# A gather ring of 32 rows handed over in two groups of 16 instead of four of 8, with ScalarE's copies gathered ahead of its fill

## The chip, the cores and the metric

The kernel runs on one core of a Trainium2 chip. Its time is the device time of one execution in microseconds; the median of several executions is compared. The core's engines work side by side and meet at semaphores: TensorE (PE, with its weight loads PEld), VectorE (DVE), ScalarE (ACT), GpSimd (POOL) and SyncE (SP), beside 16 DMA engines.

## The reference

A graph network on 6250 nodes of 256 features with 100 000 edges, sorted by destination: a two-layer GNN, a mixture of experts, a second GNN with edge weights, and a feed-forward block on the larger half of the nodes. What matters here are the sums over edges, which stand in it three times:

```python
neigh = x[col]                                             # twice, in the first GNN
agg = jax.ops.segment_sum(neigh, row, num_segments=n)
...
gathered = edge_weight[:, None] * node_states[edge_src]    # once, in the second GNN
aggregate = jax.ops.segment_sum(gathered, edge_dst, num_segments=n)
updated = node_states @ W_self.T + b_self + aggregate @ W_msg.T + b_msg
```

The first GNN also divides by the number of edges of a node, which the kernel gets as a 257th column of ones.

## The kernel before

The kernel is a row of stages, each closed before the next begins. First the edges are sorted into a table of 832 chunks (`NCH`) of 128 edges, each chunk with edges into one tile of 128 nodes only (49 tiles, `NT`). `sum_over_edges` then runs three times, as sum0, sum1 (unweighted, 257 columns) and sum2 (weighted, 256 columns); dense GNN stages follow each.

One call of `sum_over_edges` works like this. `got` is a ring of 32 rows (`SU`), a row being one chunk: 128 gathered node vectors. It is used in 26 rounds (`STEPE`), and is handed over in `GROUPS` groups of `EU` rows, four of 8.

- ScalarE (`fill`, L713) copies the row numbers of one group's chunks from `edge_row` to `row_slot` once TensorE has used that group up (`s_sum`, a count of products of four rows), and counts up the group's `s_rows[h]`.
- GpSimd waits for `s_rows[h]` through `gate` (a wait and an increment), then issues the group's indirect DMAs one by one (L751), each of which brings 128 vectors of 1 KB into one row of the ring and counts on `s_got[h]`.
- TensorE waits for all DMAs of a group, and then multiplies each row by its one-hot matrix (L769), four rows to a turn `k` (`HALF` = 4), eight turns to a round (`PER` = 8). Turns use two halves of PSUM by turns, so turn k waits until VectorE has added turn k-2 (`s_added`).
- VectorE adds the four results of a turn to the tiles' sums (L834), and builds the one-hot matrices of the turn four turns on (`build`, L800: a comparison; in sum2 also L805: times the edge weight). Four turns of one-hot matrices are held.

So the order within each engine is the order of the program; the engines are held together by semaphores alone.

In sum2 two tiles' own rows per round are multiplied by `W_self` on the side (`owns` is 2 for 24 rounds, then 1, then 0). For own row q of a round, ScalarE copies it to `own_row` (L723), TensorE transposes it behind the fourth row of the half of the round (L777), ScalarE copies the transpose (`own_flip`, L731), TensorE multiplies it behind the twelfth row of that half (L787, L789), and ScalarE writes the product over the node rows (L735). Before the change ScalarE does the first two copies around the fill of group 2q, and the last behind the fill of group 2q+1.

Of the kernel before, what the change touches and what calls it, by code (L numbers as in the profile page):

```python
# [16 lines left out]
ACT = mybir.ActivationFunctionType  # L17
# [9 lines left out]
D = 256  # L27
# [6 lines left out]
EC = 784  # L34
EROWS = E // EC
ETAIL = E - EROWS * EC
EU = 8
GROUPS = 4
SU = GROUPS * EU
HALF, QUARTERS = 4, 4  # L40
NCH = -(-((E + NT * (P - 1)) // P) // SU) * SU
# [55 lines left out]
def gate(eng, sem, value, passed):  # L97


    eng.wait_ge(sem, value)  # L100
    eng.sem_inc(passed, 1)
# [438 lines left out]
def flat(ap):  # L540
    return ap.rearrange("p a d -> p (a d)")
# [118 lines left out]
def sum_over_edges(p, source, order, weighted, own=None):  # L660
# [3 lines left out]
    nc = p.nc  # L664
    with ExitStack() as ctx:
# [10 lines left out]
        else:  # L676
            banks = [p.ps(f"sums{i}", [P, 512], ctx) for i in range(8)]
            sums = [[banks[half * HALF + j][:, 0:cols] for j in range(HALF)] for half in range(2)]
        s = lambda name: p.sem(name, ctx)
        s_rows = [s(f"s_rows{h}") for h in range(GROUPS)]  # L680
        s_got = [s(f"s_got{h}") for h in range(GROUPS)]

        s_added = [s(f"s_added{j}") for j in range(HALF)]
        s_filled, s_ready, s_built, s_onehot, s_sum = (
            s("s_filled"), s("s_ready"), s("s_built"), s("s_onehot"), s("s_sum"))
        if own is not None:
            own_rhs, own_biases = own
            own_row, own_flip = p.sb("own_row", [P, 2, D], F32, ctx), p.sb("own_flip", [P, 2, D], F32, ctx)
            own_bias = p.weight1[0:1, 0:D]
            ps_flip = [p.ps(f"own_ps_flip{q}", [P, 512], ctx) for q in range(2)]  # L690
            ps_own = [p.ps(f"own_ps{q}", [P, 512], ctx) for q in range(2)]
            s_put, s_flip, s_copied, s_own, s_taken, s_kept = (
                s("own_" + x) for x in ("s_put", "s_flip", "s_copied", "s_own", "s_taken", "s_kept"))
        block = ctx.enter_context(nc.Block())
        STEPE = NCH // SU
        PER = SU // HALF
        assert STEPE > NT // 2

        def over_steps(eng, step):

            if own is None:
                with eng.Fori(0, STEPE) as i:
                    step(i, 0)
            else:
                with eng.Fori(0, NT // 2) as i:
                    step(i, 2)
                for i in range(NT // 2, STEPE):
                    step(i, NT % 2 if i == NT // 2 else 0)

        @block.scalar  # L710
        def _(act):
            def fill(h, c0):
                nc.scalar.activation(row_slot[:, h * EU:(h + 1) * EU], p.edge_row[:, bass.ds(c0, EU)],  # L713
                                     ACT.Copy).then_inc(s_rows[h], 1)
            for h in range(GROUPS):
                fill(h, h * EU)

            def step(i, owns):
                for h in range(GROUPS):
                    q = h // 2  # L720
                    if h % 2 == 0 and q < owns:

                        nc.scalar.activation(own_row[:, q, :], flat(p.xb[:, bass.ds(2 * i + q, 1), :]),  # L723
                                             ACT.Copy).then_inc(s_put, 1)

                    act.wait_ge(s_sum, PER * i + 2 * h + 2)
                    fill(h, SU * i + SU + h * EU)
                    if q < owns:
                        if h % 2 == 0:
                            act.wait_ge(s_flip, 2 * i + q + 1)  # L730
                            nc.scalar.activation(own_flip[:, q, :], ps_flip[q][:, 0:D], ACT.Copy).then_inc(s_copied, 1)  # L731
                        else:

                            gate(act, s_own, 2 * i + q + 1, s_taken)
                            nc.scalar.activation(flat(p.xb[:, bass.ds(2 * i + q, 1), :]), ps_own[q][:, 0:D],  # L735
                                                 ACT.Copy).then_inc(s_kept, 1)

            over_steps(act, step)
            if own is not None:
                act.wait_ge(s_kept, NT)  # L740

        @block.gpsimd
        def _(pool):
            if not weighted:
                pool.wait_ge(s_ready, 1)
            with pool.Fori(0, STEPE) as i:
                for h in range(GROUPS):

                    gate(pool, s_rows[h], i + 1, s_filled)
                    for u in range(h * EU, (h + 1) * EU):  # L750
                        pool.indirect_dma_start(  # L751
# [3 lines left out]
        @block.tensor  # L755
        def _(pe):

            pe.wait_ge(s_ready, 1)

            def step(i, owns):  # L760
                for k in range(PER):
                    if k % 2 == 0:
                        pe.wait_ge(s_got[k // 2], 16 * EU * i + 16 * EU)
                    pe.wait_ge(s_onehot, PER * i + k + 1)

                    pe.wait_ge(s_added[HALF - 1], PER * i + k + 1)
                    for j in range(HALF):
                        n = k * HALF + j
                        mm = nc.tensor.matmul(sums[k % 2][j], onehot[:, (k % QUARTERS) * HALF + j, :], got[:, n, :],  # L769
                                              start=True, stop=True)  # L770
                        q = n // (SU // 2)
                        if n % (SU // 2) == 3 and q < owns:

                            mm.then_inc(s_sum, 1)
                            pe.wait_ge(s_put, 2 * i + q + 1)
                            for kb in range(KB):
                                last = nc.tensor.transpose(ps_flip[q][:, kb * P:(kb + 1) * P],  # L777
                                                           own_row[:, q, kb * P:(kb + 1) * P], p.ident[:])
                            last.then_inc(s_flip, 1)
                        elif j == HALF - 1:  # L780
                            mm.then_inc(s_sum, 1)
                        if n % (SU // 2) == 11 and q < owns:


                            pe.wait_ge(s_copied, 2 * i + q + 1)
                            for kb in range(KB):
                                nc.tensor.matmul(ps_own[q][:, 0:D], own_flip[:, q, kb * P:(kb + 1) * P],  # L787
                                                 own_rhs[kb], start=(kb == 0), stop=False)
                            nc.tensor.matmul(ps_own[q][:, 0:D], p.ones[0:1, :], own_bias[:], start=False,  # L789
                                             stop=True).then_inc(s_own, 1)  # L790

            over_steps(pe, step)

        @block.vector
# [1004 lines left out]
```

## Time and profile before

| what | us |
|---|---|
| median of 3 runs (lowest, highest) | 6428.04 (6422.06, 6429.55) |
| the profiled execution, and its span | 6429.23, 6427.5 |
| GpSimd busy | 4260.0 (66%) |
| TensorE products busy | 3487.3 (54%) |
| VectorE busy | 3084.6 (48%) |
| ScalarE busy | 835.2 (13%) |

Shares are of the whole span, over stages with different limits, so the stage has to be looked at by itself. Instructions stand by line: L751 is the gather, L769 the product with a one-hot matrix, L834 the add, L800 and L805 the build, L713 the fill. "Idle before" is the time that the engine stood still just ahead of an instruction, with what ended it behind the arrow; "issue" means that nothing that the profile shows ended it. In the timeline each line is a start, a duration, and the instruction; several instructions of one kind in a row are merged into one line (x4, x16), with the stretch that they cover. A product of two float32 matrices is two MATMUL instructions here. The granted clock of TensorE (PEclk) is 1.00 at 2.4 GHz and 0.50 at 1.2 GHz.

### The profile page before, as it was taken

The page shows a single profiled execution, that of the slowest core. Times are in us where ns is not written, and L with a number is a line of the kernel's source. Part 1 is how long each engine was busy: PE and PEld are TensorE (multiplying, and loading weights), DVE is VectorE, ACT ScalarE, POOL GpSimd, SP SyncE. Part 2 cuts the span into 40 slices and gives each one's busy share as a digit, 9 for nine tenths or more (in the row PEclk, how much of TensorE's full clock was granted, in tenths as well). Part 3 has the DMA queues.
Part 4 walks back from the last instruction along what each step waited for, and adds up shares of the span by engine and source line. Part 5 has one row for each costly group of instructions (what it writes and reads, how often), then busy time and mean ns, then how long its engine had stood idle before and what let it go on. Part 6 is the DMA issues. An engine that isn't in the chain of part 4 may idle for free. (4 is left out here: it accounts for less than half of the span.)

```text
span 6427.5 us, 65016 instructions
## 1 busy us (share of the span) xinstructions
PE 3487.3 (54%) x13002; PEld 2705.3 (42%) x13002; DVE 3084.6 (48%) x7641; ACT 835.2 (13%) x2249; POOL 4260.0 (66%) x4989
## 2 busy tenths in 40 slices
PE   0047406555556255555553299997046566654474
PEld 0023204444445144444433188886034444443363
DVE  6999714444446444444476111110455555558413
ACT  0036400000001100000022022221010000002211
POOL 0778767777776777777763777777757777770213
PEclk9999757777777577777775599998567877877587
DMA  4000213333332233333330355554343333342013
GB/s 176 0 1 0 50 29 103 102 102 103 102 103 45 88 102 102 102 103 102 102 50 23 117 189 182 182 187 126 114 127 100 100 99 100 99 97 51 12 48 96
DMA packets 344464, 597.17 MB, mean 93 GB/s; under 512 B 105694, under 2 KB 217986, under 8 KB 344406
## 3 DMA queue, kind: packets, MB, share of 16 engines
q0 software_dynamic: 173120, 363.72, 20.9%
q1 hardware_dynamic: 170198, 231.80, 11.2%
q10 hardware_dynamic: 1088, 1.05, 0.1%
q14 instruction: 42, 0.34, 0.0%
q8 instruction: 16, 0.26, 0.0%
HBM read 509.38 MB, written 90.15 MB: 93 GB/s over the span
## 5 line engine op out<-in xcount | busy, mean ns | idle before, releaser
L769 PE MATMUL sum_sums<-sum_got,sum_onehot 128*128 128x257 f32 (+1 forms) x4992 | 1826.2, 540 | 1886.0 <-DMA sum_got<-xn,sum_row_slot 1289.3
L769 PEld LDWEIGHTS sum_sums<-sum_got,sum_onehot 128*128 128x128 f32 x4992 | 1362.2, 282 | 2312.9 <-issue 1513.1
L751 POOL DMA_INDIRECT sum_got<-xn,sum_row_slot x1664 | 1656.0, 995 | 561.0 <-issue 522.0
L834 DVE TENSOR_TENSOR acc<-acc,sum_sums 128x257 f32 (+1 forms) x2496 | 1053.9, 422 | 1658.0 <-PE sum_sums L769 1389.5
L751 POOL DMA_INDIRECT sum_got<-h,sum_row_slot x832 | 810.8, 975 | 264.7 <-issue 253.1
L978 POOL DMA_INDIRECT table<-moe_sc_rec,moe_sc_addr x588 | 573.7, 976 | 207.4 <-issue 201.9
L978 POOL DMA_INDIRECT table<-sort_sc_rec,sort_sc_addr x441 | 531.3, 1205 | 151.0 <-issue 145.4
L713 ACT ACTIVATE sum_row_slot<-edge_row 128x8 int32 (+1 forms) x324 | 66.6, 208 | 3393.4 <-PE sum_sums L769 3171.7
L109 POOL MEMSET idle<- 1x2 f32 x8 | 0.7, 89 | 689.7 <-ACTq L1255 364.0
L800 DVE TENSOR_TENSOR sum_onehot<-iota,edge_local 128x512 f32<-128x512 f32 x636 | 435.6, 686 | 36.7 <-PEq L1753 36.6
L1489 PE MATMUL moe_f_ps_h<-moe_f_xT,xb 128*128 128x256 f32 x1792 | 397.9, 380 | 6.4 <-DMA xb<-in_L_ffn_W 6.4
L1500 PE MATMUL moe_f_ps_y<-xb,moe_f_hT 128*128 128x256 f32 x1792 | 396.0, 379 | 0.0
L1489 PEld LDWEIGHTS moe_f_ps_h<-moe_f_xT,xb 128*128 128x128 f32 x1792 | 341.8, 191 | 53.6 <-issue 6.8
L1500 PEld LDWEIGHTS moe_f_ps_y<-xb,moe_f_hT 128*128 128x128 f32 x1792 | 336.2, 190 | 43.4
L295 PE MATMUL sort_placed<-acc 128*128 128x416 f16 x1380 | 263.0, 343 | 130.9 <-DVE acc L360 50.0
L1514 ACT ACTIVATE moe_f_hT<-moe_f_ps_h,moe_b 128x256 f32<-128x256 f32 x448 | 212.0, 473 | 578.1 <-PE moe_f_ps_h L1489 577.5
L240 ACT ACTIVATE acc<-acc,edge_row 128x128 f16<-128x128 f16 x686 | 219.6, 390 | 500.5 <-DVE acc L340 500.3
L1526 DVE TENSOR_SCALAR moe_f_xT<-moe_f_ps_x,ln_g,ln_b 128x256 f32<-128x256 f32 x112 | 55.8, 540 | 398.6 <-PE moe_f_ps_x L1474 398.6
L978 POOL DMA_INDIRECT table<-gnn_sc_rec,gnn_sc_addr x196 | 202.2, 1032 | 66.9 <-issue 55.9
L295 PEld LDWEIGHTS sort_placed<-acc 128*128 128x128 f16 x1380 | 122.5, 98 | 271.5 <-ACT acc L240 137.4
L1545 DVE TENSOR_TENSOR moe_f_y<-moe_f_ps_y,moe_b 128x256 f32<-128x256 f32 x112 | 42.3, 420 | 340.6 <-PE moe_f_ps_y L1500 340.6
L408 DVE TENSOR_TENSOR_SCAN acc<-sort_ones_row,sort_b3start,sort_mask 128x343 f32<-128x343 bf16 (+2 forms) x196 | 201.3, 1027 | 3.5
(405 smaller groups left out, 3770.4 us busy)
## 6 DMA issues: line engine op xcount, KB each, us to landing
xb<-in_L_ffn_W SPq DMA_DIRECT2D x112, 1024.0 KB, 7.8
sum_got<-xn,sum_row_slot POOLq DMA_INDIRECT x1664, 2.8
moe_in<-acc SPq DMA_DIRECT2D x28, 512.0 KB
moe_f_xin<-moe_in SPq DMA_DIRECT2D x56, 256.0 KB
moe_out<-moe_f_y SPq DMA_DIRECT2D x56, 256.0 KB
sum_got<-h,sum_row_slot POOLq DMA_INDIRECT x832, 2.8
xn<-xb SPq DMA_DIRECT2D x14, 896.0 KB
table<-moe_sc_rec,moe_sc_addr POOLq DMA_INDIRECT x588
```

Source lines behind the costliest of these rows:

```text
L240: nc.scalar.activation(hot[:, j, NCH + part * P:NCH + (part + 1) * P], hot[:, j, NCH + 2 * P:NCH + 3 * P], ACT.Copy, scale=value[:, bass.d ...
L295: mm = nc.tensor.matmul(placed[part][:, half, 0:NCH // 2], hot[:, slot, NCH + part * P:NCH + (part + 1) * P], hot[:, slot, half * (NCH // ...
L408: c.done(nc.vector.tensor_tensor_scan(rank[:, u % 2, part], ones_row[:, part], mask[:, u % 3, part], start, ALU.mult, ALU.add))
L713: nc.scalar.activation(row_slot[:, h * EU:(h + 1) * EU], p.edge_row[:, bass.ds(c0, EU)], ACT.Copy).then_inc(s_rows[h], 1)
L751: pool.indirect_dma_start(got[:, u, 0:D], None, source, bass.IndirectOffsetOnAxis(ap=row_slot[:, u:u + 1], axis=0)).then_inc(s_got[h], 16)
L769: mm = nc.tensor.matmul(sums[k % 2][j], onehot[:, (k % QUARTERS) * HALF + j, :], got[:, n, :], start=True, stop=True)
L800: ins = nc.vector.tensor_tensor(out, number, local, ALU.is_equal)
L834: nc.vector.tensor_tensor(a, a, sums[k % 2][j], ALU.add).then_inc(s_added[j], 1)
L978: pool.indirect_dma_start(self.table, bass.IndirectOffsetOnAxis(ap=self.addr[:, u:u + 1], axis=0), self.rec[:, u, :], None, bounds_check=P ...
L1489: mm = nc.tensor.matmul(ps_h[j % 4][:, 0:FT], w1[:, wk, kb, j * P:(j + 1) * P], xT[:, kb, :], start=(kb == 0), stop=(kb == KB - 1))
L1500: mm = nc.tensor.matmul(ps_y[blk][:, 0:D], hT[:, k, j, blk * P:(blk + 1) * P], w2[:, wk, j, :], start=(j == 0), stop=(j == HB - 1))
L1514: nc.scalar.activation(hT[:, k, j, :], ps_h[j % 4][:, 0:FT], func, bias=bias).then_inc(s_act, 1)
```

## The change

The ring keeps its 32 rows, but is handed over in two groups of 16: two semaphores for row numbers and two for arrivals instead of four each, fills of 16 row numbers, and a wait of TensorE for 16 gathers at a time. The sizes of turns, the number of gathers, products, adds and builds stay. In sum2, ScalarE does all three copies of own row h in front of the wait for the products of half h and of its fill.

```diff
--- before.py
+++ after.py
@@ -34,8 +34,8 @@
 EC = 784
 EROWS = E // EC
 ETAIL = E - EROWS * EC
-EU = 8
-GROUPS = 4
+EU = 16
+GROUPS = 2
 SU = GROUPS * EU
 HALF, QUARTERS = 4, 4
 NCH = -(-((E + NT * (P - 1)) // P) // SU) * SU
@@ -717,23 +717,19 @@
 
             def step(i, owns):
                 for h in range(GROUPS):
-                    q = h // 2
-                    if h % 2 == 0 and q < owns:
-
-                        nc.scalar.activation(own_row[:, q, :], flat(p.xb[:, bass.ds(2 * i + q, 1), :]),
+                    if h < owns:
+
+                        nc.scalar.activation(own_row[:, h, :], flat(p.xb[:, bass.ds(2 * i + h, 1), :]),
                                              ACT.Copy).then_inc(s_put, 1)
-
-                    act.wait_ge(s_sum, PER * i + 2 * h + 2)
+                        act.wait_ge(s_flip, 2 * i + h + 1)
+                        nc.scalar.activation(own_flip[:, h, :], ps_flip[h][:, 0:D], ACT.Copy).then_inc(s_copied, 1)
+
+                        gate(act, s_own, 2 * i + h + 1, s_taken)
+                        nc.scalar.activation(flat(p.xb[:, bass.ds(2 * i + h, 1), :]), ps_own[h][:, 0:D],
+                                             ACT.Copy).then_inc(s_kept, 1)
+
+                    act.wait_ge(s_sum, PER * i + PER // GROUPS * (h + 1))
                     fill(h, SU * i + SU + h * EU)
-                    if q < owns:
-                        if h % 2 == 0:
-                            act.wait_ge(s_flip, 2 * i + q + 1)
-                            nc.scalar.activation(own_flip[:, q, :], ps_flip[q][:, 0:D], ACT.Copy).then_inc(s_copied, 1)
-                        else:
-
-                            gate(act, s_own, 2 * i + q + 1, s_taken)
-                            nc.scalar.activation(flat(p.xb[:, bass.ds(2 * i + q, 1), :]), ps_own[q][:, 0:D],
-                                                 ACT.Copy).then_inc(s_kept, 1)
 
             over_steps(act, step)
             if own is not None:
@@ -759,8 +755,8 @@
 
             def step(i, owns):
                 for k in range(PER):
-                    if k % 2 == 0:
-                        pe.wait_ge(s_got[k // 2], 16 * EU * i + 16 * EU)
+                    if k % (PER // GROUPS) == 0:
+                        pe.wait_ge(s_got[k // (PER // GROUPS)], 16 * EU * i + 16 * EU)
                     pe.wait_ge(s_onehot, PER * i + k + 1)
 
                     pe.wait_ge(s_added[HALF - 1], PER * i + k + 1)
```

## Rows read from the trace of the kernel before

**Rows 1.** Groups by line: name, shapes, count, busy us, mean ns, idle before

```profile
L769 PE MATMUL sum_sums<-sum_got,sum_onehot 128*128 128x257 f32 (+1 forms) x4992 | 1826.2, 540 | 1886.0 <-DMA sum_got<-xn,sum_row_slot 1289.3 <-DMA sum_got<-h,sum_row_slot 517.4 <-DVE sum_onehot L800 53.3
```

**Rows 2.** L751 alone: duration in ns min/median/max; idle before it, times, by releaser

```profile
L751 POOL DMA_INDIRECT sum_got<-xn,sum_row_slot x1664: 940/946/1462, 933.0 to 5795.7; - x185
...
  issue: 775.1, 2494
  ACT sum_row_slot L713: 50.5, 2
```

**Rows 3.** L751 by stage: stretch, length, POOL busy (count), clock, DMA share, GB/s

```profile
932.90:1996.80 1063.90, 810.63 (x832) 0.73 0.36 102
2175.60:3239.60 1064.00, 810.79 (x832) 0.73 0.37 102
4698.10:5796.70 1098.60, 845.37 (x832) 0.79 0.36 99
```

**Rows 4.** Timeline in sum0, a burst of TensorE that starts at 1240.89

```profile
1238.01 0.94 POOL L751 DMA_INDIRECT sum_got<-xn,sum_row_slot  x1 [0.30 <-issue]
...
1239.26 0.94 POOL L751 DMA_INDIRECT sum_got<-xn,sum_row_slot  x1 [0.30 <-issue]
...
1240.89 5.23 PE L769 MATMUL sum_sums<-sum_got,sum_onehot 128*128 128x257 f32 x16 [3.14 <-DVE sum_onehot L800]
...
1246.65 0.69 DVE L800 TENSOR_TENSOR sum_onehot<-iota,edge_local 128x512 f32<-128x512 f32 x1
1246.84 1.32 POOL L751 DMA_INDIRECT sum_got<-xn,sum_row_slot  x1 [0.30 <-issue]
...
1249.71 1.07 POOL L751 DMA_INDIRECT sum_got<-xn,sum_row_slot  x1 [0.30 <-issue]
```

**Rows 5.** Timeline in sum0, the burst after it, from 1251.45

```profile
1251.45 6.76 PE L769 MATMUL sum_sums<-sum_got,sum_onehot 128*128 128x257 f32 x16 [5.32 <-DMA sum_got<-xn,sum_row_slot]
...
1257.35 0.95 POOL L751 DMA_INDIRECT sum_got<-xn,sum_row_slot  x1 [0.30 <-issue]
1257.48 0.68 DVE L800 TENSOR_TENSOR sum_onehot<-iota,edge_local 128x512 f32<-128x512 f32 x1
```

**Rows 6.** Stretches of both bursts, all engines; columns: busy (count) of PE, PEld, DVE, ACT, POOL

```profile
1244.00:1250.80 6.80, 2.12 (x10) 1.52 (x8) 4.49 (x10) 0.21 (x1) 5.26 (x6) 1.00 0.32 98
...
1251.50:1257.60 6.10, 6.10 (x15) 4.81 (x16) 1.73 (x5) 0.00 (x0) 4.58 (x6) 0.50 0.36 107
```

**Rows 7.** Timeline in sum2: three bursts with own rows on the side

```profile
4858.63 3.65 PE L769 MATMUL sum_sums<-sum_got,sum_onehot 128*128 128x256 f32 x8 [3.43 <-DMA sum_got<-xn,sum_row_slot]
...
4862.52 2.11 DVE L834 TENSOR_TENSOR acc<-acc,sum_sums 128x256 f32 x4 [3.56 <-PE sum_sums L769]
...
4865.66 1.21 POOL L751 DMA_INDIRECT sum_got<-xn,sum_row_slot  x1 [0.30 <-issue]
...
4868.43 1.07 POOL L751 DMA_INDIRECT sum_got<-xn,sum_row_slot  x1 [0.30 <-issue]
...
4871.92 1.05 PEld L787 LDWEIGHTS sum_own_ps<-wT,sum_own_flip 128*128 128x128 f32 x4
...
4873.93 1.99 PE L769 MATMUL sum_sums<-sum_got,sum_onehot 128*128 128x256 f32 x8
...
4905.66 1.45 POOL L751 DMA_INDIRECT sum_got<-xn,sum_row_slot  x1 [0.30 <-issue]
...
4909.91 1.45 POOL L751 DMA_INDIRECT sum_got<-xn,sum_row_slot  x1 [0.30 <-issue]
```

**Rows 8.** Timeline: VectorE's adds in the last burst of sum0 and of sum2

```profile
2012.42 2.12 DVE L834 TENSOR_TENSOR acc<-acc,sum_sums 128x257 f32 x4 [7.03 <-PE sum_sums L769]
...
2015.06 2.12 DVE L834 TENSOR_TENSOR acc<-acc,sum_sums 128x257 f32 x4
...
5811.05 2.11 DVE L834 TENSOR_TENSOR acc<-acc,sum_sums 128x256 f32 x4 [6.10 <-PE sum_sums L769]
...
5814.50 2.10 DVE L834 TENSOR_TENSOR acc<-acc,sum_sums 128x256 f32 x4
```

## The prediction

> **What bounds the kernel now.** I read the groups by line first, then GpSimd's gather line alone, then its busy time by stage, and last the timeline of single rounds. The three stages that sum over edges issue 832 gathers each, and in all three GpSimd is the engine that never rests. The reader is to see in [rows 1] that TensorE's products of these stages wait mostly for the gathers' DMAs (1289.3 and 517.4 us), and in [rows 2] that GpSimd's own gaps ahead of a gather are nearly all "issue", 775.1 us over 2494 of them, 0.3 us each, with only two waits for ScalarE's fill, at the start of stages. So the ring never runs empty of free rows: a free row is always there before GpSimd wants it. The pace is a gather's own 0.946 us (the median in [rows 2]) and the 0.30 us gap, 1.25 us, and what comes on top.
>
> What comes on top is seen by stage in [rows 3]: 810.63, 810.79 and 845.37 us for 832 gathers, where 832 x 0.946 would be 787.1. The surplus is 23.6, 23.7 and 58.3 us, 105.6 in all. Its cause is in [rows 4]: VectorE builds a one-hot matrix from 1246.65 to 1247.34, and the gather that starts within it, at 1246.84, takes 1.32 instead of 0.95; the next build, a turn of 2.64 us later at 1249.29 ([rows 8] has the turn), catches the 1.07 at 1249.71. In [rows 5] the gather at 1257.35 starts just ahead of the build at 1257.48 and takes 0.95. So a gather pays when its start falls into a build, and not otherwise.
>
> **The change, part by part.** Time is worked out against the profiled run, 6429.23 us (span 6427.5 and 1.7 around it); the median of the three runs is 1.2 us lower, which I take off at the end.
>
> 1. Fewer hand-overs. Per 32 rows two gates of GpSimd go (3 stages x 26 rounds x 2 = 156), as do two small fills of ScalarE and two of TensorE's waits. In [rows 4] 1238.01 is the eighth gather of a group (TensorE's burst starts on it), so the gather at 1239.26 is the first behind a gate: its gap is 0.30, as inside a group. The gates are worth 0. Bound: if each were worth a whole gap, 156 x 0.30 = 47 us gained; nothing says so.
>
> 2. The ring turns over in halves. GpSimd may start on a half when TensorE has done all of it in the round before. TensorE's burst starts 2.88 us after the last gather's start (1238.01 to 1240.89, [rows 4]). Eight rows take 5.23 there and 6.76 in [rows 5]; sixteen at the slower pace are 13.5 us. With 0.4 us for the fill, the half is free 16.8 us after its last gather started; GpSimd has 16 gathers of the other half to issue and comes back after 17 x 1.25 = 21.2 us. Cover: 4.4 us. Cost 0; a burst longer than 17.9 us would use the cover up.
>
> 3. ScalarE's copies ahead of the fill (third sum only). The fill now stands behind the wait for the transposes, the copy of them, the wait for the own product and the copy into the node rows. Who waits for that is GpSimd's next use of the half. In [rows 7] a burst starts at 4858.63; the first four adds run 4862.52 to 4864.63, 3.9 to 6.0 us after it. The third four products reuse that PSUM half, so they start no earlier than 6.0 and take 1.99 at full clock (the row at 4873.93). The own product takes from 4871.92 to 4873.93, 2.0 us, so it is done at 10.0, and ScalarE's 0.4 us copy at 10.4. The last four products run then, to 12.0. ScalarE is free 1.6 us before the fill's own condition comes. Cost 0; without that cover the fill would be late, and the 4 us of step 2 would still hide it.
>
> 4. The tail of each stage. TensorE now waits for 16 gathers where it waited for 8, and what stands behind that wait at the end of a stage is the whole last half: four products of four rows instead of two, with VectorE's adds and builds behind each. The last gather lands when it did, and the next stage starts only when VectorE is through. In the last burst of the first sum VectorE's turns are 2.64 us apart (2012.42 to 2015.06, [rows 8]), in the third 3.45 (5811.05 to 5814.50), since it builds and weights there. TensorE keeps ahead of that once its clock is up. So two more turns cost 2 x 2.64, 2 x 2.64 and 2 x 3.45: 5.3 + 5.3 + 6.9 = 17.5 us, on the path in full. Bounds: 2 x 3.38 = 6.8 us for each unweighted stage if TensorE stays at half clock (half of the 6.76 in [rows 5]), so 17.5 to 20.5.
>
> 5. The surplus. The number of builds stays; where they fall changes. Now two builds follow a burst's start, then there will be four. Bursts come in two kinds, [rows 4 to 6]. In the early kind the clock is at 1.00 from 1244.00 on, 3.1 us after the start, and the first build catches the seventh gather behind the group's last (0.37), the second one more (0.12 to 0.13). In the late kind the clock stays at 0.50 for 6.1 us and the first build begins 0.13 after that gather started: nothing. Turns are 2.64 apart and two gathers 2.50, so after a caught gather each further build catches one again for 0.13. A burst of 16 rows then costs 0.37 + 3 x 0.13 = 0.76 in the early kind and at most 2 x 0.13 = 0.26 in the late one, none at least. Now it is 23.6 / 52 = 0.46 per 16 rows, between them; kinds alternate, as a delayed gather also moves the next burst. I keep that mean for the first two sums: 0, with the ends 52 x (0.76 - 0.46) = +16 and 52 x (0 - 0.46) = -24 us for each.
> In the third sum two builds follow one another in each turn, so nearly every turn catches a gather. Its turns of 3.45 against three gathers of 3.75 make short and long catches alternate: 0.26 and 0.12 in one burst, 0.50 and 0.50 in another [rows 7]. Now it is 58.3 / 52 = 1.12 per 16, so 0.56 per 8, and with 0.38 and 1.00 as the two kinds 29% are of the dear one. With four turns I continue the alternation: 0.26 + 0.12 + 0.50 + 0.14 = 1.02 and 0.50 + 0.50 + 0.14 + 0.50 = 1.64; at 29% the mean is 1.20, that is 52 x 0.08 = +4 us. Ends: 52 x (1.02 - 1.12) = -5 and 52 x (1.64 - 1.12) = +27.
>
> The Trainium skill has a rule on this in SBUF — State Buffer, section "SBUF: two separate sides": VectorE and GpSimd share a port pair, whichever instruction starts first holds it for its whole length and the other blocks. The long gathers of [rows 4] agree; the pair in [rows 5] does not, as the build starts inside the gather and takes its usual 0.68. Taken at its word, the rule prices builds by their number, which stays: step 5 would be 0, and the sum 17.5.
>
> The sum: 0 + 0 + 0 + 17.5 + 4 = +21.5; 6429.2 + 21.5 - 1.2 = 6449.5, so 6450 us.
>
> **The rivals.**
> A, not slower: the surplus falls. With four turns in one burst all builds lie between two last gathers, so no delay of an earlier burst shifts the seventh gather any more; if then every burst is of the late kind, the price is 52 x (0.26 - 0.46) x 2 = -21 and -5 in the third sum, -26 in all, against +17.5: 6428 - 8 = 6420. It decides when the first build begins more than 8.75 us (seven gathers) after a half's last gather. For it: the late kind is common and misses by only 0.13. Against it: a burst with no catch brings the next one forward, which leads back into the early kind.
> B, dearer: all bursts early. 16 + 16 + 27 = +59 beside the tails, 6428 + 76 = 6504. Against it the same alternation.
> C, the ring becomes the bound: GpSimd waits for fills. It takes bursts of over 17.9 us; step 2 gives 13.5, with 2.0 for the own product 15.5. If the third sum's bursts came to 20 us, 52 x 2.1 = 109 us, 6559 us with the rest.
> D, the gates had a price that the gaps don't show: -47, so 6403.
> That the copies do not move as said can't change the time as long as step 3's cover holds.
>
> **How the numbers follow.** The forecast, 6441 to 6466, has 0.58; A 0.20 (6405 to 6441); B 0.10; C 0.06; D 0.06. About 0.2% of the time, 13 us, is what a measurement of this kernel tells from no change: under 6415 is faster, over 6441 slower. Slower: nearly all of the forecast less its lower edge, B and C, 0.72. Same: most of A and that edge, 0.20. Faster: D and the deep end of A, 0.08. The range 6421 to 6485 leaves out C, D, the lower third of A and B's upper half, some 0.2.
>
> **What would show it.** Step 1: gaps of 0.30 at the ends of halves. Step 2 and 3: no wait of a gather for ScalarE's fill beyond the stages' starts; bursts of 11 to 14 us. Step 4: last burst of each stage with four turns, and the next stage beginning 17 to 20 us later in sum over the three, counted from the last gather. Step 5: gathers' busy time of the three stages near 811, 811 and 850. The prediction is wrong if that busy time moves by more than 20 us in sum, or if GpSimd's gaps hold waits for the fill.

## The result, and the profile after

| | before | after |
|---|---|---|
| median of the runs measured together, us | 6426.68 (8 runs) | 6460.96 (8 runs, 6459.4 to 6464.4) |
| profiled execution, us | 6429.23 | 6463.66 |

The ratio is 1.0055, 95% interval 1.0044 to 1.0065: 0.55% slower, 34 us. Three quantities of the sums over edges carry all of it, and each is read in the same way in every kernel below: the gathers' busy time (their line by stage), the gaps between the gathers of one sum (832 gathers have 831 gaps), and the tail (from the end of a sum's last gather to the end of VectorE's last add, from the timeline). The gaps and tails are my sums over the instructions of the trace.

| three sums together, us | before | after | moved |
|---|---|---|---|
| gathers busy | 2466.8 | 2440.6 | -26.2 |
| gaps between gathers | 759.3 | 802.2 | +42.9 |
| tails | 61.68 | 80.14 | +18.5 |
| sum | | | +35.2 (profiled executions: +34.4) |

First the gather's line by stage, the answer to [rows 3]; columns are stretch, length, GpSimd's busy time (count), granted clock, DMA share, GB/s. The code has moved up by four lines: the gather is L747, the product L765, the add L830, the builds L796 and L801.

```profile
932.20:1998.30 1066.10, 798.50 (x832) 0.74 0.36 102
2183.50:3247.50 1064.00, 796.20 (x832) 0.74 0.37 102
4711.30:5824.80 1113.50, 845.91 (x832) 0.75 0.36 97
```

The unweighted sums hold 12.1 and 14.6 us less of lengthened gathers than in [rows 3], the third 0.5 more. Yet the sums are no shorter. Why is seen in the same line alone, the answer to [rows 2]:

```profile
L747 POOL DMA_INDIRECT sum_got<-xn,sum_row_slot x1664: 940/946/1463, 932.3 to 5823.7; - x185
...
  issue: 797.0, 2476
  ACT sum_row_slot L713: 71.5, 20
```

The median gather is the same 0.946 us, but "issue" and the gaps put down to the fill come to 868.5 us against 825.6: the 42.9 us. Of the 18 more gaps put down to the fill, 17 lie inside the third sum and last 0.30 or 0.31 us like any other gap; the other stands ahead of a sum. So none is a wait that the change brought. The number of gaps is the same, so a few of them must be long. The view of GpSimd's waits gives the longest (the last column):

```profile
POOL sum_got L747 <- issue: 797.0, 2476, 2.4
```

The timeline shows one, in the first sum:

```profile
1073.83 0.94 POOL L747 DMA_INDIRECT sum_got<-xn,sum_row_slot  x1 [0.30 <-issue]
1075.08 0.95 POOL L747 DMA_INDIRECT sum_got<-xn,sum_row_slot  x1 [0.30 <-issue]
...
1078.32 0.94 POOL L747 DMA_INDIRECT sum_got<-xn,sum_row_slot  x1 [2.29 <-issue]
```

The reader is to see an engine that stands still for 2.29 us and is held by nothing that the profile names. Counting from 0, the gather at 1075.08 is number 112 of its sum. There are seven such stops in each sum, behind gathers 112, 224, 336, 448, 560, 672 and 784, each of 2.28 to 2.39 us: 21 stops x 2.04 us above the usual gap = 42.9 us. In the kernel before, no gap between two gathers of a sum is over 0.45 us. What ends a stop is seen in the trace's records of the arrival semaphores. A gather has landed when the last of its 16 counts has arrived there. GpSimd goes on 1.80 us after the landing of gather 111 (or 223, 335 and so on), the last gather of the half before; this holds for all 21 stops to within 0.001 us. From the landing of the newest gather it is anything from 0.42 to 0.62 us. So a stop is timed from the landing that completes the other half.

TensorE's products in the groups by line, the answer to [rows 1] with the same columns:

```profile
L765 PE MATMUL sum_sums<-sum_got,sum_onehot 128*128 128x257 f32 (+1 forms) x4992 | 1544.5, 470 | 2218.0 <-DMA sum_got<-xn,sum_row_slot 1486.6 <-DMA sum_got<-h,sum_row_slot 617.8 <-DVE acc L830 112.3
```

TensorE does the same products in less time (470 ns for 540 each) and waits longer for the gathers' DMAs. It was not the bound before and is not now.

The end of the first and of the third sum, the answer to [rows 8]: the last half of the ring now has four turns behind one wait.

```profile
1997.29 0.95 POOL L747 DMA_INDIRECT sum_got<-xn,sum_row_slot  x1 [0.30 <-issue]
...
2010.27 6.00 PE L765 MATMUL sum_sums<-sum_got,sum_onehot 128*128 128x257 f32 x16 [15.21 <-DMA sum_got<-xn,sum_row_slot]
2014.26 2.12 DVE L830 TENSOR_TENSOR acc<-acc,sum_sums 128x257 f32 x4 [15.47 <-PE sum_sums L765]
...
2016.90 2.12 DVE L830 TENSOR_TENSOR acc<-acc,sum_sums 128x257 f32 x4
...
2022.17 2.12 DVE L830 TENSOR_TENSOR acc<-acc,sum_sums 128x257 f32 x4
...
5846.14 2.10 DVE L830 TENSOR_TENSOR acc<-acc,sum_sums 128x256 f32 x4
...
5849.58 2.10 DVE L830 TENSOR_TENSOR acc<-acc,sum_sums 128x256 f32 x4
```

From 1998.24, where the last gather ends, to 2024.29, the end of the last add, are 26.1 us, against 20.4 before. The turns are still 2.64 and 3.44 us apart.

Two bursts in the first sum, the answer to [rows 4] and [rows 5], one of the late kind and one that stands across the stop:

```profile
1062.39 0.95 POOL L747 DMA_INDIRECT sum_got<-xn,sum_row_slot  x1 [0.30 <-issue]
1062.61 0.68 DVE L796 TENSOR_TENSOR sum_onehot<-iota,edge_local 128x512 f32<-128x512 f32 x1
...
1070.79 0.68 DVE L796 TENSOR_TENSOR sum_onehot<-iota,edge_local 128x512 f32<-128x512 f32 x1
1071.21 1.08 POOL L747 DMA_INDIRECT sum_got<-xn,sum_row_slot  x1 [0.30 <-issue]
...
1082.07 0.95 POOL L747 DMA_INDIRECT sum_got<-xn,sum_row_slot  x1 [0.30 <-issue]
1082.42 0.68 DVE L796 TENSOR_TENSOR sum_onehot<-iota,edge_local 128x512 f32<-128x512 f32 x1
...
1085.05 0.68 DVE L796 TENSOR_TENSOR sum_onehot<-iota,edge_local 128x512 f32<-128x512 f32 x1
...
1085.82 0.95 POOL L747 DMA_INDIRECT sum_got<-xn,sum_row_slot  x1 [0.30 <-issue]
```

The first burst starts at 1056.57 and the second at 1076.75. Their clocks, all engines by stretch, the answer to [rows 6]:

```profile
1056.60:1062.50 5.90, 5.90 (x14) 4.70 (x15) 1.50 (x4) 0.00 (x0) 4.38 (x6) 0.50 0.37 107
...
1079.70:1082.60 2.90, 2.19 (x10) 1.56 (x9) 1.79 (x5) 0.00 (x0) 2.29 (x3) 1.00 0.36 102
```

A gather still pays only when it starts within a build. Over the whole trace, 477 gathers before and 436 after start within a build; the others take 0.96 us at most. The 625 and 706 builds that start within a gather take 0.69 us in the median, like the rest. The first burst is at 0.50 for 5.9 us, and its first build misses. The second has its full clock 3 us after its start and by its clock would be a dear one, but behind the stop the gathers stand 2 us further on, and its first builds catch none.

### The profile page after: what moved, and what is told of

Its sections match the earlier page's. It is cut to its first block and busy times, and to the rows that moved or that the text cites. A ratio compares the mean times of both kernels' runs of the same rounds, so it can differ in the third digit from the quotient of the medians.

```text
span 6461.9 us, 64394 instructions
## 1 busy us (share of the span) xinstructions
PE 3188.6 (49%) x13002; PEld 2484.4 (38%) x13002; DVE 3060.4 (47%) x7641; ACT 814.2 (13%) x2087; POOL 4233.9 (66%) x4989
## 5 line engine op out<-in xcount | busy, mean ns | idle before, releaser
L765 PE MATMUL sum_sums<-sum_got,sum_onehot 128*128 128x257 f32 (+1 forms) x4992 | 1544.5, 470 | 2218.0 <-DMA sum_got<-xn,sum_row_slot 1486.6
L765 PEld LDWEIGHTS sum_sums<-sum_got,sum_onehot 128*128 128x128 f32 x4992 | 1159.0, 241 | 2579.2 <-issue 2322.2
L747 POOL DMA_INDIRECT sum_got<-xn,sum_row_slot x1664 | 1644.4, 988 | 589.5 <-issue 529.6
L830 DVE TENSOR_TENSOR acc<-acc,sum_sums 128x257 f32 (+1 forms) x2496 | 1052.3, 422 | 1716.9 <-PE sum_sums L765 1448.6
L747 POOL DMA_INDIRECT sum_got<-h,sum_row_slot x832 | 796.2, 957 | 279.0 <-issue 267.4
L796 DVE TENSOR_TENSOR sum_onehot<-iota,edge_local 128x512 f32<-128x512 f32 x636 | 435.0, 685 | 38.0 <-PEq L1749 37.8
L713 ACT ACTIVATE sum_row_slot<-edge_row 128x16 int32 (+1 forms) x162 | 34.6, 216 | 2529.4 <-PE sum_sums L765 2306.6
```

The lines of the kernel that those rows point to most:

```text
L747: pool.indirect_dma_start(got[:, u, 0:D], None, source, bass.IndirectOffsetOnAxis(ap=row_slot[:, u:u + 1], axis=0)).then_inc(s_got[h], 16)
L796: ins = nc.vector.tensor_tensor(out, number, local, ALU.is_equal)
L830: nc.vector.tensor_tensor(a, a, sums[k % 2][j], ALU.add).then_inc(s_added[j], 1)
```

## The experiments

Each ratio is taken against runs of the kernel before on the same chip. The medians come from several chips, so the ratios are what compares. The table is for looking up; the columns in the middle are the three sums together, as above.

| kernel | arrival semaphores | median us | ratio (95%) | gathers busy | gaps | stops | tails |
|---|---|---|---|---|---|---|---|
| before | 4 of 8 | 6426.68 | 1 | 2466.8 | 759.3 | 0 | 61.7 |
| after | 2 of 16 | 6460.96 | 1.0055 (1.0044, 1.0065) | 2440.6 | 802.2 | 21 | 80.1 |
| 1 four arrivals | 4 of 8 | 6432.41 | 1.0013 (1.0004, 1.0022) | 2449.8 | 759.3 | 0 | 79.6 |
| 2 two arrivals | 2 of 16 | 6459.04 | 1.0055 (1.0041, 1.0069) | 2442.0 | 802.5 | 21 | 78.8 |
| 3 copies first | 4 of 8 | 6424.54 | 1.0002 (0.9993, 1.0011) | 2461.9 | 759.3 | 0 | 62.5 |
| 4 two gates | 4 of 8 | 6425.03 | 1.0002 (0.9993, 1.0011) | 2470.1 | 759.6 | 0 | 61.9 |
| 5 three arrivals | 16, 8, 8 | 6445.04 | 1.0022 (1.0012, 1.0031) | 2465.4 | 759.9 | 0 | 79.6 |
| 6 by turns | 4 of 8 | 6444.37 | 1.0025 (1.0014, 1.0036) | 2464.8 | 760.0 | 0 | 78.8 |
| 7 two of eight | 2 of 8 | 6446.08 | 1.0031 (1.0018, 1.0045) | 2442.4 | 814.8 | 21 | 55.5 |
| 8 ScalarE builds | 4 of 8 | 6321.55 | 0.9840 (0.9826, 0.9853) | 2360.5 | 759.5 | 0 | 63.4 |
| 9 change, ScalarE builds | 2 of 16 | 6437.77 | 1.0021 (1.0011, 1.0030) | 2362.2 | 860.3 | see below | 76.6 |
| 10 eight groups | 8 of 4 | 6407.00 | 0.9970 (0.9960, 0.9981) | 2457.4 | 759.7 | 0 | 52.3 |
| 11 eight groups, ScalarE builds | 8 of 4 | 6311.84 | 0.9827 (0.9814, 0.9841) | 2358.8 | 759.2 | 0 | 55.5 |

**1. Where do the stops come from?** My theory: from the arrival semaphores, two of 16 where there were four of 8. The rival: from the fills and gates of 16. The changed kernel with four arrival semaphores; TensorE waits for two of them at the start of a half.

```diff
-                            ...row_slot[:, u:u + 1], axis=0)).then_inc(s_got[h], 16)
+                            ...row_slot[:, u:u + 1], axis=0)).then_inc(s_got[u // 8], 16)
-                        pe.wait_ge(s_got[k // (PER // GROUPS)], 16 * EU * i + 16 * EU)
+                        for h in range(k // 2, k // 2 + 2):
+                            pe.wait_ge(s_got[h], 16 * 8 * i + 16 * 8)
```

> The changed kernel, but the gathers count on four arrival semaphores of 8 rows again; TensorE waits for two of them at the start of a half, GpSimd keeps its two gates. Theory R (GpSimd's 21 stops of 2.3 us, one behind every 112 gathers of a sum, hang on how many gathers share an arrival semaphore): the stops go, 0.30 us gaps throughout. Rival G (they hang on the gates or fills, two per round instead of four): the 21 stops stay, time within 0.2% of the changed kernel, 6461 us. If the stops go, two cases for the time: with the surplus of the gathers unmoved at 79 us, 21 x 2.04 = 43 us less than the changed kernel, 6418; with the mean spacing of gathers in the first two sums held at 1.28 us (it was 1.279 before and 1.282 and 1.279 after, stops included), the surplus comes back there and only the third sum gains, 14 us, 6447.

GpSimd's waits:

```profile
POOL sum_got L747 <- issue: 754.1, 2476, 0.3
```

No stop: "issue" has fallen by 42.9 us from the 797.0 of the changed kernel, in the same 2476 gaps. The tails stay (79.6), and the gathers' busy time goes back up a little, by 9.2 us. So the stops hang on the arrival semaphores, and the fills and gates have no part in them. The time, 6432 us, lies between the two cases given, 6418 and 6447: the lengthened gathers came back in part.

**2. Is that all of the change?** The kernel before, with its four gates and fills and its order on ScalarE, and only the arrivals and TensorE's wait as in the change.

```diff
-                            ...row_slot[:, u:u + 1], axis=0)).then_inc(s_got[h], 16)
+                            ...row_slot[:, u:u + 1], axis=0)).then_inc(s_got[h // 2], 16)
-                    if k % 2 == 0:
-                        pe.wait_ge(s_got[k // 2], 16 * EU * i + 16 * EU)
+                    if k % 4 == 0:
+                        pe.wait_ge(s_got[k // 4], 16 * 16 * i + 16 * 16)
```

> The kernel before, but the gathers of 16 rows count on one arrival semaphore (two in all) and TensorE waits for 16; the four gates of GpSimd and the four fills of 8 stay, ScalarE's order too. Theory R: GpSimd stops for 2.3 us behind every 112 gathers, 21 times, the tails grow by 18.5 us as in the change, and the time is that of the changed kernel within 0.2%, 6450 to 6472 us. Rival G: no stops; tails alone, 6427 + 18 = 6445 us or less, if the surplus falls as well.

The source view of its gather:

```profile
  issue: 801.4, 2439
  ACT sum_row_slot L713: 67.0, 57
```

868.4 us, as after the change (868.5), 21 stops, and the same ratio of 1.0055. This part alone, semaphores and TensorE's wait together, is the whole loss.

**3 and 4. The other parts alone.** ScalarE's copies in front of the fill in the kernel before (3), and the fills, gates and ScalarE order of the change with TensorE still waiting for 8 gathers at a time on four semaphores (4).

```diff
-                    act.wait_ge(s_sum, PER * i + 2 * h + 2)
-                    fill(h, SU * i + SU + h * EU)
...
+                    act.wait_ge(s_sum, PER * i + 2 * h + 2)
+                    fill(h, SU * i + SU + h * EU)
```

Kernel 4, against the changed kernel (beside the four semaphores of 1):

```diff
-                    if k % (PER // GROUPS) == 0:
-                        pe.wait_ge(s_got[k // (PER // GROUPS)], 16 * EU * i + 16 * EU)
+                    if k % 2 == 0:
+                        pe.wait_ge(s_got[k // 2], 16 * 8 * i + 16 * 8)
```

> The kernel before with the second part of the change alone: four groups of 8, ScalarE's copies for own rows in front of the fill of their group. Both theories: no difference, 6427 us within 0.2%; the fill is hidden by 24 rows of the ring. If the order of the copies had a part in the 34 us, up to 10 us would be seen in the third sum.

> The changed kernel's gates and fills alone: two groups of 16 row numbers, two gates of GpSimd per round, ScalarE's copies in front; but four arrival semaphores of 8 and TensorE starting on 8 rows, as before the change. The theory that gates and fills are worth nothing: 6425 us within 0.2%, tails as before, no stops. If 156 gates fewer were worth a gap each, 47 us less.

Both 1.0002 (0.9993 to 1.0011). Neither the copies nor the 156 gates less are worth anything that can be measured: gaps 759.3 and 759.6 us.

**5 and 6. How many semaphores, or how many gathers on each?** In the changed kernel, 16 gathers in a row share a semaphore. Theory L blames that; theory N the number of semaphores in turn; a rival E says that what helps is a semaphore that is complete early. Kernel 5 gives the first half one semaphore of 16 and the second half two of 8; kernel 6 counts the even and the odd gathers of each half. As in 1, TensorE waits at the start of a half for all the semaphores of that half.

```diff
-    ...row_slot[:, u:u + 1], axis=0)).then_inc(s_got[h], 16)
+    ...row_slot[:, u:u + 1], axis=0)).then_inc(s_got[(0, 0, 1, 2)[u // 8]], 16)
```

```diff
-    ...row_slot[:, u:u + 1], axis=0)).then_inc(s_got[h], 16)
+    ...row_slot[:, u:u + 1], axis=0)).then_inc(s_got[2 * h + u % 2], 16)
```

> The changed kernel, with its first half of the ring on one arrival semaphore of 16 gathers and its second half on two of 8. In the changed kernel GpSimd stops for 2.3 to 2.4 us behind the gathers 112, 224, 336 and so on of a sum (counted from 0), each the first of a half: 112, 336, 560 and 784 of the second half, 224, 448 and 672 of the first. Theory L (a stop belongs to the half whose gathers share one semaphore): stops only where the half just begun, or the half just left, is the first one: three in a sum (behind 224, 448, 672) or four (behind 112, 336, 560, 784); gap sum 259.2 or 261.3 us a sum against 267.4 and 253.1; 9 or 12 stops in all, 19 to 25 us above the kernel with four arrival semaphores (1.0013 of the time before), so 6443 to 6457 us depending on how much of the surplus comes back. Theory N (the number of semaphores in turn decides, and three is too few): seven stops in each sum as in the changed kernel, 6459 us. Theory N with three enough: no stop, 6432 us.

> The changed kernel with two arrival semaphores for each half, which count the even and the odd gathers of it (8 each), where the kernel with four arrival semaphores and no stops had the first eight on one and the last eight on the other. TensorE waits for both at the start of a half, so everything else is the changed kernel. Theory N or a theory of the count on one semaphore (four semaphores with 8 gathers each are enough): no stops, gap sum 253.1 us in each sum, 6432 us as with four arrivals in blocks. Rival E (what helps is a semaphore that is complete early, before the half is at its end; here both are complete only with the last two gathers, so nothing is complete earlier than in the changed kernel): seven stops of 2.3 us in each sum, gap sum 267.4, 6459 us.

GpSimd's waits in 5, and in 6:

```profile
POOL sum_got L747 <- issue: 756.0, 2480, 0.3
```

```profile
POOL sum_got L747 <- issue: 756.3, 2481, 0.3
```

No stops in either. L falls: half of the ring still has 16 gathers on one semaphore, and nothing stops. E falls as well: in 6 both semaphores are complete only with the last two gathers. What is left is N, with three enough. The times, 6445 and 6444 us, are above the 6432 given for no stops: the gathers' busy time is 15 us higher than in 1.

**7. Two semaphores of 8.** If the number alone decides, two must stop GpSimd even when each counts 8. In the kernel before, groups 0 and 2 share one semaphore and 1 and 3 the other; so that the counts stay clear, a group is filled only when the one two ahead is used up.

```diff
-                    fill(h, SU * i + SU + h * EU)
+                    fill((h + 2) % GROUPS, SU * i + (h + 2) * EU)
-                            ...row_slot[:, u:u + 1], axis=0)).then_inc(s_got[h], 16)
+                            ...row_slot[:, u:u + 1], axis=0)).then_inc(s_got[h % 2], 16)
-                        pe.wait_ge(s_got[k // 2], 16 * EU * i + 16 * EU)
+                        pe.wait_ge(s_got[k // 2 % 2], 16 * EU * (2 * i + k // 4 + 1))
```

> The kernel before with two arrival semaphores, each counting every second group of 8 (groups 0 and 2 on one, 1 and 3 on the other), TensorE still waiting for 8 rows at a time. So that the counts stay unambiguous, ScalarE fills a group's row numbers only when the group two ahead of it has been used, so at most two groups are under way: the ring is as deep as one of 16 rows. That costs waits of GpSimd for the fill where a burst ends late (a burst of 6.76 us that starts 2.9 us behind a group's last gather ends 9.7 us behind it, and the fill takes 0.4 more; eight gathers and gaps take 10.0), up to about 0.5 us at each of 104 groups of a sum; the total time is therefore no measure here, the single gaps are. Theory N2 (the stops come with two arrival semaphores in turn, whatever they count): gaps of 1 to 2.4 us that end on nothing the profile shows, seven in a sum, behind gathers 112, 224 and so on. Theory S16 (they come with 16 gathers on each of the semaphores under way): no such gap, only the waits for the fill.

Its timeline at the same place:

```profile
1075.53 0.95 POOL L751 DMA_INDIRECT sum_got<-xn,sum_row_slot  x1 [0.30 <-issue]
1078.85 0.94 POOL L751 DMA_INDIRECT sum_got<-xn,sum_row_slot  x1 [2.37 <-issue]
```

The stops are back, seven in each sum, at the same gathers, of 1.84 to 3.02 us. Each again ends 1.80 us after the landing of the last gather of the group before, while the distance from the newest landing goes from 0.01 to 1.16 us. So for these gathers it is the number: with two semaphores in turn there are stops, with three, four or eight none, whether a semaphore counts 4, 8 or 16 gathers. The kernel's gaps also hold waits for late fills; the longest is 4.04 us, near the end of a sum, where about 0.5 was expected. Its time measures nothing here.

That number is not the whole condition for other transfers. The scatters of the sort, which count on seven semaphores of seven, have one such gap behind their transfer 112 too, in every kernel here. Before the change:

```profile
352.31 0.97 POOL L978 DMA_INDIRECT table<-sort_sc_rec,sort_sc_addr  x1 [1.41 <-issue]
```

**8. Is it VectorE's builds that lengthen the gathers?** The kernel before with the builds on ScalarE: the difference of node number and position, its absolute value, then 1 less that, cut off at 0; in the third sum times the weight.

```diff
+    nc.scalar.activation(onehot[:, k * HALF + j, :], p.iota[:], ACT.Abs,
+                         bias=p.edge_local[:, bass.ds(c + j, 1)], scale=-1.0).then_inc(s_built, 1)
...
+    ins = nc.scalar.activation(out, out, ACT.Relu, bias=p.ones[:, 0:1], scale=-1.0)
-    ins = nc.vector.tensor_tensor(out, number, local, ALU.is_equal)
```

> The kernel before, with the one-hot matrices built by ScalarE (distance to the number, then 1 minus it cut at 0, then times the weight in the third sum) in place of VectorE, four turns ahead as before. Theory S (a gather whose start falls into a build of VectorE waits for the build's end, and nothing else lengthens gathers): every gather takes 0.946 us, the surplus of 105.6 us goes, gaps stay at 0.30, and the tails lose VectorE's builds; 6427 - 106 - 5 = 6316 us. Rival (the surplus is the gathers' own, by the DMA or by any engine's traffic): the busy time of the gathers stays near 811, 811 and 845 us, and the time within 0.5% of 6427. Rival (ScalarE is too slow): TensorE waits for one-hot matrices and GpSimd for fills; ScalarE's 2 to 3 us per turn stand against 5.1 us that a turn has.

The source view of its gather, durations in ns as min/median/max:

```profile
L776 POOL DMA_INDIRECT sum_got<-xn,sum_row_slot x1664: 940/946/990, 932.3 to 5689.2; - x185
```

The longest gather takes 0.99 us where it took 1.46 [rows 2]. The busy time is 106.3 us less, and 6321.55 us stand against an expected 6316: the whole surplus of 105.6 us was the builds'. The tails did not get the 5 us shorter that were expected with it (63.4 for 61.7 us).

**9. The change without the surplus.** If the surplus is taken out of both kernels, what the change costs should be stops and tails alone.

It is kernel 8 with the change made to it; what differs from both is how ScalarE's loop puts fills and builds together:

```diff
-                    act.wait_ge(s_sum, PER * i + PER // GROUPS * (h + 1))
-                    fill(h, SU * i + SU + h * EU)
+                    for k in range(h * each, (h + 1) * each):
+                        act.wait_ge(s_sum, PER * i + k + 1)
+                        if k == (h + 1) * each - 1:
+                            fill(h, SU * i + SU + h * EU)
+                        build(k % QUARTERS, SU * i + (k + QUARTERS) * HALF, PER * i + k + QUARTERS + 1)
```

> The changed kernel (two groups of 16, two arrival semaphores) with ScalarE building the one-hot matrices, so that no build of VectorE can lengthen a gather. What is left of the change are the stops and the longer tails. Against the kernel before with ScalarE's builds (6322 us): 21 stops of 2.04 us above a gap, 43 us, and two more turns of VectorE's adds at the end of each stage, 2.1 to 2.6 us each, 13 to 16 us: 6378 to 6381 us, busy time of the gathers 787 us per sum. If the stops came from builds, they would go: 6335 to 6338.

The first two sums came as expected: gaps of 267.3 and 267.2 us, seven stops each, tails 4.5 and 4.1 us longer than in 8. The third did not: its gaps are 325.7 us, 58 us more, and the median of 6437.77 us lies as much above the 6378 to 6381 expected. The source view, then the timeline there:

```profile
  issue: 788.3, 2437
  ACT sum_row_slot L729: 138.4, 59
```

```profile
5020.57 0.38 ACT L754 ACTIVATE xb<-sum_own_ps 128x256 f32 x1 [5.44 <-PE sum_own_ps L810]
5020.85 1.26 ACT L715 ACTIVATE sum_onehot<-iota,edge_local 128x128 f32<-128x128 f32 x4
...
5030.83 0.20 ACT L729 ACTIVATE sum_row_slot<-edge_row 128x16 int32 x1
...
5031.85 0.94 POOL L772 DMA_INDIRECT sum_got<-xn,sum_row_slot  x1 [2.43 <-ACT sum_row_slot L729]
```

ScalarE stands 5.44 us for the own product, as the copies now go first, and its builds queue behind that (one for each turn, 1.26 + 0.72 + 1.28 us in this sum). The fill stands behind three of them and comes at 5030.83, and GpSimd waits for it. This is the effect that rival C named, the ring as the bound, but not by its condition: the bursts of this sum take 10.5 to 12.0 us and not over 17.9, and it is ScalarE that is late.

The stops of the first two sums again end 1.80 us after the landing of gather 111 and its like. In the third the wait for the fill stands right before gather 112, so that gather starts late, and GpSimd goes on 2.25 us behind its end, 1.96 to 3.32 us after that landing.

**10 and 11. The other way.** If tails are worth what step 4 says, smaller groups gain: eight of 4, a wait per turn, with VectorE's builds (10) and with ScalarE's (11). ScalarE's waits and copies are moved to fit; the cut shows the rest.

```diff
-EU = 8
-GROUPS = 4
+EU = 4
+GROUPS = 8
-                    if k % 2 == 0:
-                        pe.wait_ge(s_got[k // 2], 16 * EU * i + 16 * EU)
+                    pe.wait_ge(s_got[k], 16 * EU * i + 16 * EU)
```

> The kernel before with the ring handed over in eight groups of 4 rows, one turn each, ScalarE's three copies behind the fills of the first and third group of a half round. The tail theory: the last burst of a stage has one turn instead of two, 2.64 + 2.64 + 3.45 = 8.7 us less; no stops, as the semaphores are eight. With the surplus unmoved 6425 - 9 = 6416 us. Bursts of one turn run at half clock throughout; if their builds fall behind the gather that the early kind catches, the first two sums' surplus falls as well, by up to 20 us each: 6376. If instead each build catches one, it rises to at most 208 x 0.37 = 77 us a sum: 6520.

> Both what shortens: ScalarE's builds and eight groups of 4 rows. Gathers at 787 us per sum, 0.30 us gaps, and tails of one turn: 2.1 to 2.6 us less in each stage than the kernel before with ScalarE's builds (6322 us), 6314 to 6316 us. If one-turn bursts at half clock keep TensorE behind the gathers (a turn takes 3.4 to 3.9 us against 5.0 for four gathers), nothing is won: 6322.

The tails fall by 9.4 us in 10 (one turn of 2.64, 2.64 and 3.45 in each sum would be 8.7), the gathers' busy time by another 9.4; the median is 0.3% under the kernel before. 11 is the fastest of all, 1.73% under it; nearly all of that is the builds' (8 alone is 1.60% under it, and the intervals of 8 and 11 overlap). Its tails are 7.9 us shorter than in 8.

## Why the prediction was right and where it was wrong

The direction came out, and the time fell inside the range given (6450 was given, 6461 measured), but not by the sum that was made: the largest term of the change was missing from it, and another came out with its sign turned. That these two errors, +42.9 us and about -30, nearly cancelled is luck. By one of the signs that the prediction set itself it was wrong: the gathers' busy time moved by 26.2 us, more than the 20 allowed.

**Steps 1 and 2, where a stop was missed.** That fewer hand-overs are worth 0 holds for the gates and fills themselves (experiment 4: 1.0002). That the ring's turning over in halves costs 0 holds for the ring: TensorE's bursts took 10.5 to 12.1 us, about the 11 to 14 given, and no gap inside a sum but the stops is over 0.45 us. But the steps counted every part of the hand-over, gates, fills and TensorE's waits, and not what the halving of arrival semaphores does to GpSimd itself: 21 stops of 2.3 us, +42.9 us. No rival held it. It could not be read from the gathers of the kernel before, which always used four semaphores; only its scatters hint at it, by the gap of 1.41 us shown under experiment 7. A bound on that edit was still owed, and the step gave one only for the gates.

**Step 3 was right**, with its cover measured almost to the tenth. In the third sum after the change:

```profile
4860.41 3.75 PE L765 MATMUL sum_sums<-sum_got,sum_onehot 128*128 128x256 f32 x8 [9.43 <-DMA sum_got<-xn,sum_row_slot]
...
4870.24 0.38 ACT L728 ACTIVATE xb<-sum_own_ps 128x256 f32 x1 [5.24 <-PE sum_own_ps L785]
...
4872.21 0.22 ACT L713 ACTIVATE sum_row_slot<-edge_row 128x16 int32 x1 [1.59 <-PE sum_sums L765]
```

ScalarE has the own product copied 10.2 us after the burst's start (given: 10.4) and then waits 1.59 us for the fill's own condition (given: 1.6); in the 49 halves with own rows this wait is 1.48 to 1.60 us. Experiment 3 says the same of the time. Experiment 9 shows what the step also said, that without this cover the fill is late; but there the 4 us of step 2 did not hide it, as the step had it.

**Step 4 was right**: 18.5 us for 17.5, as 5.6 + 5.8 + 7.1 for 5.3 + 5.3 + 6.9. What is above the two turns is a last burst that starts 0.2 to 0.8 us later behind the last gather; that start is 10.4 to 13.0 us behind it in both kernels.

**Step 5 was wrong in size and sign.** It kept the mean surplus of the unweighted sums and gave +4 in all; measured were -12.1 and -14.6 there and +0.5 in the third, within the ends of -24 and +16 but not near the value taken. The failing clause is "I keep that mean". I sorted the bursts of both traces by when the clock rises (under or over 3.45 us behind a burst's start): before, 44 and 42 of 100 bursts of a sum were of the early kind, with 0.49 and 0.51 us of surplus each; after, 10 and 8 of 48, with 0.51 and 0.43 for bursts of 16 rows. The late ones had 0.04, and have 0.14 and 0.12. So the mix moved to the cheap kind, as rival A had it, and the early kind fell short of its 0.76.

The stops seem to have a part in that. The three kernels with VectorE's builds and 21 stops have 2440.6 to 2442.4 us of busy time, even 7 with its bursts of 8 rows; all those without stops have 2449.8 to 2470.1. In 5 and 6, the same halves without stops, it is 2465.4 and 2464.8 us, 1 to 2 from the kernel before, as step 5 had it. But experiment 1 has no stops either and 2449.8 us; what sets how builds meet gathers there stays open. Without the stops the prediction's sum is close in 5 and 6, with 1.0022 and 1.0025, 14 and 16 us over the kernel before, where the steps gave 21.5; in 1 it is 1.0013, 8 us.

That the builds are the cause of the surplus, which step 5 rested on, is shown by experiment 8. The Trainium skill, SBUF — State Buffer, section "SBUF: two separate sides", has one of the two engines block the other for a whole instruction; by the rows at 1062.39 and 1062.61 above, a gather and a build that starts inside it both take their usual time, 0.95 and 0.68 us. So the measurement keeps the rule for gathers that start within a build only.

**What the rivals missed.** A's mechanism came in part, in the first two sums alone (-26.7 us there; it gave -21 there and -5 in the third), and did not decide, as the stops outweighed it. B and C did not come; D fell with experiment 4.

**What stays open.** The profile names nothing that holds GpSimd in a stop. The records show that its end is timed from the landing that completes the group before; what GpSimd does in the 1.80 us from there they do not show. Why a stop comes at gather 112 and every 112 from there, why three semaphores are enough for the gathers, and why scatters on seven have a like gap, no run here tells.

## What to carry to other kernels

Count semaphores as a resource of a queue: when groups are merged, the arrival semaphores of the DMAs need not be merged with the fills and gates, as TensorE can wait on two. A sum of costs that leaves out one edit as bookkeeping needs a bound for it, too; and a right total is no proof of its terms, as here +42.9 us was missing from it and a term of +4 came out at -26. A group at the end of a closed stage costs its whole length there, so smaller groups are worth trying first where gates are free.

## What the runs showed of the hardware that I had not expected

- GpSimd's indirect gathers of 128 rows stop every 112 of them when they count on two semaphores in turn (2.2 to 2.4 us in the changed kernel and in 2; 1.84 to 3.02 us in 7 at 8 gathers each), and not with three, four or eight.
- Such a stop ends 1.80 us after the landing of the last gather of the group before, to within 0.001 us in all 63 stops of these three kernels.
- The price of the gathers' meeting with VectorE's builds differs by up to 29 us between kernels with the same gathers and builds (2440.6 to 2470.1 us of busy time), as other gathers start within a build; with the builds on ScalarE it is 0, and the gathers keep to 0.94 to 0.99 us.
